# Ternary weight preparation in the first attention stage: one matrix after the other, clips on GpSimd, conversions on ScalarE, k mix on VectorE

### What does this kernel compute?

```python
def weight_quant(w):                       # what the change prepares differently
    scale = 1.0 / jnp.clip(jnp.mean(jnp.abs(w)), 1e-5, None)
    return jnp.clip(jnp.round(w * scale), -1, 1) / scale

def bitlinear(x, w, b):                    # activations are quantised too, per row
    return activation_quant(rmsnorm(x)) @ weight_quant(w).T + b

def attn_a(x, mix_k, ...):                 # RWKV-like: a scan over time per head
    x_prev = shift_by_one(x)
    k = (x * mix_k + x_prev * (1 - mix_k)) @ Wk.T      # v and r alike
    return (sigmoid(r) * wkv(k, v, time_decay, time_first)) @ Wo.T

x = x + attn_a(layernorm(x))               # x: 2048 x 1024 per core
x = x + ffn(layernorm(x))                  # ffn: bitlinear(gelu(bitlinear(x, w1)), w2)
x = x + attn_b(layernorm(x))
x = x + ffn(layernorm(x))                  # w1: 4096 x 1024, w2: 1024 x 4096
```

### Which lines change?

The first matrix is summed in steps 0 to 2 and made ternary from step 3 on, the second is summed in steps 4 and 5 and made ternary in steps 6 and 7. Of 32 first and 32 MB of second loads, eight tiles of matrix 1 and four of matrix 2 stay in SBUF from the sum to the conversion, so 52 MB are loaded. GpSimd clips a tile in place to 1.25 times the mean, and ScalarE scales it by 2^-9 over the mean and writes fp8, whose conversion rounds to -1, 0 or 1 unit of 2^-9; the unit is put back into the later scales. The products for the k mix go to VectorE.

```diff
+UNIT = 2.0 ** -9
...
-         ("wacc", [128, 32], F32), ("stage", [128, 4096], F32), ("low", [128, 1024], FP8),
+         ("wacc", [128, 32], F32), ("stage", [128, 4096], F32), ("low", [128, 2048], FP8),
...
+SPOTS = ((0, 0, 0, 0, 0, 0, 1, 1), (1, 1, 1, 1, 2, 1, 1, 1), (0, 1, 1, 1, 1, 1, 0, 0), (0, 1, 2, 2, 2, 1, 2, 1),
+         (1, 1, 1, 2, 2, 1, 2, 1), (1, 1, 1, 1, 2, 1, 2, 1), (0, 1, 2, 1, 2, 1, 1, 1), (1, 1, 1, 1, 1, 1, 1, 0))
+RING = (4, 9, 5, 6, 8)
+W1_ONCE, W1_KEPT = (6, 7, 9, 10, 11, 13, 14, 15), (5, 0, 4, 8, 12, 1, 2, 3)
+W2_ONCE = (19, 21, 22, 23, 24, 25, 26, 27, 28, 29, 30)
+W2_FIRST = W2_ONCE + (17, 31, 18, 16, 20)
...
+def weight_plan():
+    loads = list(zip(W1_ONCE, (0, 1, 2, 3, 4, 5, 6, 8))) + list(zip(W1_KEPT, (9, 1, 2, 3, 4, 5, 6, 8)))
+    items = [("sum", n) for n in range(16)]
+    items += [("ter", 8 + W1_KEPT.index(i)) for i in (0, 4, 8, 12, 5, 1, 2, 3)]
+    for q, i in enumerate(W1_ONCE + W2_FIRST):
+        items.append(("ter" if q < 8 else "sum", len(loads)))
+        loads.append((i, RING[q % 5]))
+    first = len(loads) - 16
+    items += [("ter", first + W2_FIRST.index(i)) for i in (16, 20, 17, 18)]
+    for i, slot in W2_LAST:
+        items.append(("ter", len(loads)))
+        loads.append((i, slot))
+    return loads, items
...
+    def load_tile(e, n):
+        i, slot = LOADS[n]
+        if vacated(slot, n):
+            e.wait_ge(S["a_wt"], vacated(slot, n))
...
     def attn_a_gpsimd(e):
+        def clip(k):
+            n = ITEMS[k][1]
+            w, b = LOADS[n][0] // 16, slot_buf(LOADS[n][1])
+            if k in (16, 48):
+                e.wait_ge(S["v_wscale"], w + 1)
+            e.wait_ge(S[landed(n)[0]], landed(n)[1])
+            if k < 24 or 48 <= k < 52:
+                e.wait_ge(S["a_wt"], n + 1 if k < 24 else n + 9)
+            e.tensor_scalar(out=b, in0=b, scalar1=fc[:, 44 + w:45 + w], scalar2=fc[:, 46 + w:47 + w], op0=Alu.min,
+                            op1=Alu.max).then_inc(S["g_cl"], 1)
...
         for gg in range(8):
+            clips(*{4: (27, 28)}.get(gg, (0, 0)))
             if gg < 7:
                 a_root(e, 2 * gg + 2)
                 a_root(e, 2 * gg + 3)
+            clips(*{3: (16, 19), 4: (28, 30), 6: (48, 51), 7: (57, 60)}.get(gg, (0, 0)))
             if gg:
                 for t in (2 * gg - 2, 2 * gg - 1) if gg < 7 else ():
                     store(t)
...
+            clips(*{3: (19, 27), 4: (30, 32), 6: (51, 57), 7: (60, 62)}.get(gg, (0, 0)))
         x_roots(e, 0, 0)
+        clips(62, 64)
...
     def attn_a_tensor(e):
...
-            if gg in (4, 5):
-                e.wait_ge(S["v_wscale"], gg - 3)
+            if gg in (3, 6):
+                e.wait_ge(S["v_wscale"], gg // 3)
...
     def attn_a_scalar(e):
-        def quant(gg, spot):
-            if gg < 4:
...
-                    e.activation(b, b, Act.Abs, accum_out=g["wacc"][:, i:i + 1]).then_inc(S["a_wq"], 1)
...
-                    e.activation(W8[:, 1024 * i:1024 * i + 1024], half_buf(i), Act.Sign, bias=cst[:, 6:7],
-                                 scale=1.0, saturate=False).then_inc(S["a_q8"], 1)
...
-                e.activation(half_buf(i), half_buf(i), Act.Identity, bias=cst[:, 4:5],
-                             scale=fc[:, 36 + i // 32:37 + i // 32]).then_inc(S["a_wq"], 1)
+        def weights(gg, spot):
+            for k in items_at(gg, spot):
+                kind, n = ITEMS[k]
+                i, slot = LOADS[n]
+                if kind == "sum":
+                    b = slot_buf(slot)
+                    e.wait_ge(S[landed(n)[0]], landed(n)[1])
+                    c = k if k < 16 else k - 16
+                    if k:
+                        e.wait_ge(S["a_wt"], k)
+                    e.activation(g["low"][:], b, Act.Abs, accum_out=g["wacc"][:, c:c + 1],
+                                 saturate=False).then_inc(S["a_wt"], 1)
                     continue
+                e.wait_ge(S["g_cl"], k - 15 if k < 48 else k - 31)
+                if vacated(i // 4, n):
+                    e.wait_ge(S["a_wt"], vacated(i // 4, n))
+                e.activation(W8[:, 2048 * i:2048 * i + 2048], slot_buf(slot), Act.Identity, bias=0.0,
+                             scale=fc[:, 36 + i // 16:37 + i // 16], saturate=False).then_inc(S["a_wt"], 1)
...
-            if gg < 7:
-                product(gg + 1, 0, "a_pk", "p_k")
...
     def attn_a_vector(e, step, after):
-        def ternary(gg, spot):
...
-                    step(e.tensor_scalar(out=g["low"][:], in0=half_buf(i), scalar1=fc[:, 46 + i // 32:47 + i // 32],
-                                         scalar2=None, op0=Alu.is_lt, saturate=False))
...
-                    e.scalar_tensor_tensor(out=W8[:, 1024 * i:1024 * i + 1024], in0=half_buf(i),
-                                           scalar=fc[:, 44 + i // 32:45 + i // 32], in1=g["low"][:], op0=Alu.is_gt,
-                                           op1=Alu.subtract, saturate=False).then_inc(S["v_q8"], 1)
...
+        def mix_k(gg):
+            e.wait_ge(S["v_dif"], gg + 1)
+            if gg:
+                e.wait_ge(S["p_k"], 4 * gg)
+            for ic in range(NIC):
+                i = e.tensor_scalar_mul(out=g["xk"][:, 256 * ic:256 * ic + 256],
+                                        in0=g["dif"][:, 256 * ic:256 * ic + 256], scalar1=g["mixc"][:, ic:ic + 1])
+            i.then_inc(S["v_pk"], 1)
+            mix(gg, g["xk"], "v_pk", "v_mk")
...
+            if gg in (3, 6):
+                wsum(gg // 3 - 1)
             mix(gg, g["xv"], "a_pv", "v_mv")
...
             mix(gg, g["xr"], "a_pr", "v_mr")
+            if gg in (3, 6):
+                wscale(gg // 3 - 1)
```

More of the change, by code:

```diff
@@ L104 @@
          ("fx", [128, 96], F32), ("sqjunk", [128, C], FP8)]
-HALF_LATE = (10, 11, 12, 13, -1, -2, -3, -4, 11, 12, 13, -1, -2, -3, 14, 15, -4, 13, -1, -2, 14, -3, 15, -4,
-             16, 17, 18, 19, -1, -2, -3, -4, 16, 17)
+SPOTS = ((0, 0, 0, 0, 0, 0, 1, 1), (1, 1, 1, 1, 2, 1, 1, 1), (0, 1, 1, 1, 1, 1, 0, 0), (0, 1, 2, 2, 2, 1, 2, 1),
[4 more added lines that the diff above has]
+W2_FIRST = W2_ONCE + (17, 31, 18, 16, 20)
+W2_LAST = ((19, 6), (21, 8), (22, 9), (23, 6), (24, 8), (25, 9), (26, 8), (27, 7), (28, 9), (29, 10), (30, 11),
+           (31, 8))
+def weight_plan():
[11 more added lines that the diff above has]
+    return loads, items
+LOADS, ITEMS = weight_plan()
 NDH = ((0, 6), (6, 11), (11, 16))
@@ L123 @@
 SEMS = ["d_in", "d_ident", "d_mix", "d_ac", "d_x0", "d_x1", "d_x2", "d_x3", "d_x4", "d_x5", "d_y0", "d_y1", "d_y2", "d_y3", "d_y4", "d_y5", "d_r0", "d_r1", "d_r2", "d_r3", "d_r4", "d_r5",
-        "d_st0", "d_st1", "d_st2", "d_st3", "d_st4", "d_st5", "d_st6", "d_st7", "d_su0", "d_su1", "d_su2", "d_su3", "d_sw0", "d_sw1", "d_sw2", "d_sw3",
+        "d_st0", "d_st1", "d_st2", "d_st3", "d_st4", "d_st5", "d_st6", "d_st7", "d_st8", "d_st9", "d_st10", "d_st11",
         "d_wk", "d_wv", "d_wr", "d_wo", "d_bw",
-        "v_cst", "a_wq", "v_wsum", "p_wsum", "v_wscale", "v_q8", "a_q8", "a_lw", "a_dec",
-        "v_avar", "g_astd", "v_aln", "a_aln", "p_axt", "a_axt", "v_xc", "v_dif", "a_pk", "a_pv", "a_pr",
+        "v_cst", "v_wsum", "p_wsum", "v_wscale", "g_cl", "a_wt", "a_lw", "a_dec",
+        "v_avar", "g_astd", "v_aln", "a_aln", "p_axt", "a_axt", "v_xc", "v_dif", "v_pk", "a_pv", "a_pr",
         "v_mk", "v_mv", "v_mr", "p_k", "p_v", "p_r", "a_ek", "a_th", "v_p", "p_z", "v_zd", "v_hl", "p_rb", "v_w",
@@ L237, in half_buf @@
[L237 to L297, removed]
-            e.wait_ge(S["p_k"], 32)
-        src, a = half_src(i)
-        e.dma_start(out=half_buf(i).rearrange("p (a o) -> p a o", a=a), in_=src).then_inc(S[half_slot(i)[0]], 16)
+    def tile_src(i):
+        if i < 16:
+            return w1v[:, 4 * (i % 2):4 * (i % 2) + 4, 512 * (i // 2):512 * (i // 2) + 512], 4
+        return w2v[:, 2 * (i - 16):2 * (i - 16) + 2, :], 2
@@ new lines, in slot_buf, with landed, last_use, vacated @@
+    def slot_buf(k):
+        if k < 8:
+            return W32[:, 2048 * k:2048 * k + 2048]
+        if k < 10:
+            return g["stage"][:, 2048 * (k - 8):2048 * (k - 7)]
+        return W[:, 4096 * (k - 10):4096 * (k - 9)].bitcast(F32)
+    def landed(n):
+        return "d_st%d" % LOADS[n][1], 16 * sum(1 for m in range(n + 1) if LOADS[m][1] == LOADS[n][1])
+    def last_use(n):
+        return max(k for k, (kind, m) in enumerate(ITEMS) if m == n)
+    def vacated(slot, n):
+        before = [m for m in range(n) if LOADS[m][1] == slot]
+        return last_use(before[-1]) + 1 if before else 0
@@ new lines, in load_tile, with items_at @@
+    def load_tile(e, n):
+        i, slot = LOADS[n]
+        if vacated(slot, n):
+            e.wait_ge(S["a_wt"], vacated(slot, n))
+        if slot == 7:
+            e.wait_ge(S["d_r4"], 32)
+            e.wait_ge(S["d_r5"], 32)
+        if slot > 9:
+            e.wait_ge(S["p_k"], 32)
+        src, a = tile_src(i)
+        e.dma_start(out=slot_buf(slot).rearrange("p (a o) -> p a o", a=a), in_=src).then_inc(S[landed(n)[0]], 16)
```

(106 more changed lines are left out.)

21 lines of the change are left out of this document (removed).

### Where does the old version spend its time?

One profiled execution on the slowest core, in us unless ns is written; L12 is line 12 of the kernel. 1 busy time (PEld: TensorE's weight loads), 2 busy tenths in 40 slices (PEclk: granted clock), 3 DMA queues, 4 the chain that ended last, 5 costly groups with the idle time before them and its releaser, 6 DMA issues.

```text
span 1669.0 us, 27935 instructions; the slowest of 8 cores (1648.1 to 1669.0 us)
## 1 busy us (share of the span) xinstructions
PE 1506.5 (90%) x9237; PEld 826.5 (50%) x9268; DVE 1182.1 (71%) x2113; ACT 957.8 (57%) x1304; POOL 242.0 (14%) x272
## 2 busy tenths in 40 slices
PE   2788878876999999999998899989799999999999
PEld 2565556553344444444456566656444444444444
DVE  3676789987768777878755566655767777777774
ACT  4588878777655555555536444444346464646453
POOL 1010000001112121212101111101211212121210
PEclk9898888777899999999999999999899999999999
DMA  9999686564155555553355665554633434343423
GB/s 175 237 285 316 227 259 199 181 220 152 32 114 108 120 108 120 108 121 82 72 138 104 127 127 127 127 127 113 161 88 70 101 70 102 70 101 70 101 39 101
DMA packets 292718, 221.28 MB, mean 133 GB/s; under 512 B 240464, under 2 KB 240720, under 8 KB 292576
## 3 DMA queue, kind: packets, MB, share of 16 engines
q1 hardware_dynamic: 280352, 190.65, 44.5%
q0 software_dynamic: 12224, 28.84, 8.6%
HBM read 147.09 MB, written 31.46 MB: 107 GB/s over the span
## 4 chain that ended last, share of the span: by engine, by line
PE 69%; DVE 8%; ACT 8%; DMA 7%; issue 6%; SPq 0%; POOL 0%; DVEq 0%; ACTq 0%; POOLq 0%
PE pb L724 25%; PE pb L745 18%; PE pb L798 6%; PE pbf L745 6%; PE pb L667 2%; DMA w<-w_t 2%; DMA warena<-wr_t 2%; PE pbf L838 2%; PE pb L838 2%; PE pb L822 2%; PE pbf L854 1%; ACT w L970 1%; DMA kf<-kfT 1%; PE pb L854 1%; ACT kfT L1159 1%
## 5 line engine op out<-in xcount | busy, mean ns | idle before, releaser
L724 PE MATMUL pb<-w,xqT 128*128 128x512 fp8e4 x2048 | 454.1, 383 | 7.4 <-DVE hbuf L1482 4.9
L745 PE MATMUL pb<-w,hqT 128*128 128x512 fp8e4 x1504 | 408.6, 382 | 0.0
L724 PEld LDWEIGHTS pb<-w,xqT 128*128 128x128 bf16 x2048 | 199.7, 98 | 259.2 <-issue 41.1
L1104 ACT ACTIVATE hbuf<-hbuf 128x1024 f32<-128x1024 f32 x128 | 135.2, 1056 | 296.6 <-DVE hbuf L1482 292.6
L745 PEld LDWEIGHTS pb<-w,hqT 128*128 128x128 bf16 x1504 | 147.7, 98 | 180.0 <-issue 9.8
L745 PE MATMUL pbf<-w,hqT 128*128 128x512 fp8e4 x480 | 182.1, 379 | 0.0
L1098 ACT ACTIVATE hq<-hq,cst 128x1024 bf16<-128x1024 f16 x128 | 136.5, 1137 | 65.6 <-DVE hq L1515 65.6
L1109 ACT ACTIVATE sqjunk<-hbuf 128x1024 fp8e4<-128x1024 f32 x128 | 135.3, 1057 | 11.7
L1482 DVE SCALAR_TENSOR_TENSOR hbuf<-pb,fx,b1r 128x512 f32<-128x512 f32 x128 | 94.2, 747 | 60.2 <-PE pb L724 57.6
L1482 DVE SCALAR_TENSOR_TENSOR hbuf<-pb,warena 128x512 f32<-128x512 f32 x128 | 94.0, 747 | 52.2 <-PE pb L724 49.4
L798 PE MATMUL pb<-xnT,warena 128*128 128x256 bf16 x1024 | 120.2, 278 | 2.7 <-DVE am L1586 2.6
(11 more groups left out here) (235 smaller groups left out, 2312.2 us busy)
## 6 DMA issues: line engine op xcount, KB each, us to landing
w<-w_t SPq DMA_DIRECT2D x32, 1024.0 KB, 18.7
xt<-r_hbm SPq DMA_DIRECT2D x52, 512.0 KB, 4.7
w<-w_t SPq DMA_DIRECT2D x30, 512.0 KB, 9.0
stage<-w_t SPq DMA_DIRECT2D x28, 512.0 KB, 7.5
r_hbm<-xt SPq DMA_DIRECT2D x24, 512.0 KB, 3.2
y<-xt SPq DMA_DIRECT2D x15, 512.0 KB, 3.2
r_hbm<-xt POOLq DMA_DIRECT2D x8, 512.0 KB, 7.1
xt<-x POOLq DMA_DIRECT2D x8, 512.0 KB, 10.2
```

The costliest lines, as they stand in the source:

```text
L724: m = e.matmul(pb[cb % 4][:], xqT[n % 2][:, 128 * ic:128 * ic + 128], W8[:, 4096 * cb + 512 * ic:4096 * cb + 512 * ic + 512], start=(ic == ...
L745: m = e.matmul(m2_bank(n, oh), hqT[:, 128 * hc:128 * hc + 128], W8[:, o:o + 512], start=(hc == 0), stop=(hc == 31))
L1104: e.activation(hj, hj, Act.Gelu).then_inc(S["a_gl"], 1)
```

### What were the times without the change?

| what | value |
|---|---|
| median of the timed runs (lowest) | 1659.8 us (1658.3) |
| profiled execution, slowest of 8 cores: its time is read from its span | 1669.0 us (cores 1648.1 to 1669.0) |
| busy: TensorE, VectorE, ScalarE, GpSimd | 1506.5, 1182.1, 957.8, 242.0 us |
| first hidden matmul of the first FFN | about 411 us from the start |
| read from HBM, written | 147.09 MB, 31.46 MB |

### Did it help?

The kernel now needs 1.2% more time.

The kernel with the change takes 1677.1 us (median of four runs, 1674.5 to 1681.1), the kernel before 1659.1 us. The ratio is 1.012, with a 95% interval from 1.0098 to 1.0141: slower by 18 us in these medians, less than 2%, with 1 outside the interval, and outside the range that was given.

The account below looks back on a forecast made before the run. The prediction saw no engine full: engines take turns in program order, TensorE keeps steps near 38 us or above, and loads tie the first steps. About 28 us saved, less 6 for clips and scale, gave 1,638 us, range 1,610 to 1,664.

Parts of the forecast that it names:

- the gain: Stage before the first hidden matmuls: about 28 us saved, from the first three and last four of its steps.
- the likeliest case of the prediction: Whole kernel: time within 2% of the kernel before, chance 0.62.
- The price of a clip: GpSimd, 2,048 columns: between one and two of its 1,024-column additions, 2.3 to 4.7 us, ahead of each conversion.
- I take off 6 us: First stage: 6 us of the saving lost to GpSimd's clips and the scale now awaited in the same step.
- a rival that hung on a clip of 4.7 us: Step 3's eleven clips make 52 us, ScalarE waits in steps 3, 6; about 1,695 us; slower by over 2%: 0.08.
- the 27 us that the prediction saved on VectorE: Steps 4 to 7: second pass of the 21 half tiles that VectorE loses, 27 us of its work.
- 4 to 6 us for each of the last four: Last four of the first stage's eight steps: each 4 to 6 us shorter.
- the 1.91 assumed: ScalarE: each of 32 conversions taken at the 1.91 us of an absolute sum, 61 us.
- 21 was the bound: VectorE: 64 products of 256 columns, at most a quarter of 1.28 us each, 21 us over eight steps.
- the premise that a shorter share of ScalarE and VectorE shortens the step: First stage: engines take turns in program order, so shortening these engines' share shortens steps of about 45 us.
- 2 to 4 us for each of the first three: First three steps of the first stage, tied to the loads: each 2 to 4 us shorter.

Follow-up runs that it names:

- run 20: Not a run: the words belong to "a clip that could have run 20 us earlier", where "run" is a verb and 20 us a time.

### Why was the prediction wrong?

The main cause of the measured outcome: the clips on GpSimd cost 27 us, where the prediction took off 6. With the clips left out (large weights are then not cut) and each conversion waiting for its load alone, the kernel took 0.9955 of the time before, with the clips 1.012. About 10 us of that come from where five of the clips stand in GpSimd's order: with these moved ahead of the store and reload of x the ratio was 1.0056. The rest of the miss is the gain, which the prediction put at 28 us and which was 7.5 us without any clip. So two terms failed, by about 21 and 20 us. The ratio did end within 2% of 1, as the likeliest case of the prediction had it, but on the slower side; that is luck.

**The price of a clip was put between 2.3 and 4.7 us, from GpSimd's additions of 1,024 columns.** It took 2.03 us where nothing disturbed it and 2.3 us on average, the cheap end. The Trainium skill, GPSIMD Engine Reference, section 3.1, gives about 1.03 cycles an element for a body of at most two operations and reckons with 1.2 GHz, which for 2,048 columns would be an estimate of 1.76 us without dispatch; the trace's 2.03 us lies 0.27 us above it.

**The step that failed first: "I take off 6 us" for clips and scale.** The prediction knew of ScalarE waiting in order, but only in a rival that hung on a clip of 4.7 us, that is on GpSimd's throughput: eleven clips longer than a step, waits in steps 3 and 6, 1,695 us. The wait was the right one and the condition the wrong one. Eleven clips of 2.3 us are 25 us, short enough for the step, but ScalarE, in order, met each clip at one place, and GpSimd, in order too, had other waits ahead of it. In step 4 ScalarE stood 13.2 us for a clip that could have run 20 us earlier, had it not been behind a reload that waited for a store that waited for a residual. From there the wait went round: tanh, gate, k mix, projections. TensorE's wait for the k mix went from 34.8 to 67.2 us; 51.0 us of it stayed without clips, so about half of the growth is the clips'. Step 3 grew from 44.6 to 56.2 us, step 6 from 47.0 to 54.5. Another wait of this kind stayed in each kernel with clips in step 7: one clip there stood behind the roots for the FFN's first rows, and ScalarE waited 9.65 us for it with the change as it was. It was not moved in any run, and its price is open: with a quarter of each clip it was still 6.7 us and the step as short as without clips (43.6 against 43.3).

**Left out of the sum: GpSimd's passes hold up VectorE's.** VectorE's scans, the products behind them, the gates, differences and mixes read two inputs in SBUF. They took 19.9 us more in the stage (134.1 to 154.0 us, median of the cores), about three quarters of the 27 us that the prediction saved on VectorE by dropping the second of its two comparisons; without clips they took 134.1 us again. One difference took 3.08 us instead of 1.23 beside a clip. The Trainium skill, SBUF — State Buffer, section "Who interferes with whom", says that a VectorE instruction with two SBUF inputs contends with a GpSimd instruction that reads SBUF. The trace agrees, also in that the product that reads PSUM kept its 683 ns. The k products, with one tile from SBUF, were held up a little as well (13.2 us without clips, 14.9 with them). Clips split in four passes brought the two-input groups back to 140.8 us, but the longer clips made ScalarE wait 10 us more, and the kernel did not become faster (1.0075 against 1.0056). With only a quarter of each clip done these groups took the same 140.4 us, and the ratio was 0.9976, so with four passes most of the loss goes with the length of the clips and not with VectorE. What the hold-ups of the long passes cost in time is left open; they are part of the 17 us that the order of the five clips does not explain.

**The second step that failed: "4 to 6 us for each of the last four" steps.** It was too much without clips, too. With no clips the four took 47.8, 44.8, 48.9 and 43.3 us, against 51.1, 46.8, 47.0 and 47.2 before: 7.3 us less in all instead of 16 to 24. The work was removed as forecast (conversions 2.00 us instead of the 1.91 assumed, VectorE's k products 13.2 us where 21 was the bound), but the premise that a shorter share of ScalarE and VectorE shortens the step did not hold in proportion. Fewer tiles ahead of the second tanh took the gates' longest wait for it from 9.2 to 3.9 us and left the time the same within the noise (0.9943 against 0.9955), so that is at most a small part of it. What holds these steps is open. The loads are one candidate that no run tested: ScalarE stood 22.4 us for them without clips (median of the cores), against 13.7 before and 9.8 with the change, where GpSimd stood 33.5 us for them ahead of its clips.

**"2 to 4 us for each of the first three" steps** came out unevenly where only sums are taken: step 0 was 1.2 us longer, step 1 1.0 us and step 2 4.7 us shorter. Without clips step 0 took 48.1 us, 3.9 more than before; why is open. Step 3, in which the clips begin, lost 11.6 us. The k products on VectorE are not the cause of the loss: with them back on ScalarE and the clips in place the ratio was 1.0101, against 1.012.

### What carries over to other kernels?

Before work is moved to an idle engine, read that engine's program in order: each wait that stands ahead of the moved work, here a residual, a store and a reload, becomes a wait of the engine that uses the result. Price the hand-over by where the consumer meets it, not by throughput alone. Then look which instructions of the neighbour read two operands from SBUF in the same stretch, and measure how much longer they become.

### What did the runs show of the hardware?

Long and short passes of GpSimd share differently with VectorE. Passes of 2,048 columns (2.03 us undisturbed, 73 to 75 us in all) lengthened VectorE's two-input groups by some 20 us in the stage. The same clips in passes of 512 columns, with more busy time in all (115 us), lengthened them by 7, and were themselves drawn out, to 0.88 and 0.90 us on average from 0.75 us undisturbed. The number of passes does not set it: with a quarter of each clip, 32 passes of 512 columns instead of 128, the lengthening was 6 us.

In step 4 of the profiled cores GpSimd's longest wait for a store of 512 KB to land, ahead of the reload of the same buffer, was 1.9 us with a quarter of each clip, 6.3 us with the change as it was and 8.2 us with the clips ahead of the stores. In step 1 of the kernel with a quarter of each clip, before any clip, it was 9.3 us. What sets it was not tried.
